# A four-stage transformer kernel on eight cores: the maxima written once and added by a matmul, work moved between engines, sums 64 wide, a new instruction order

## The edit

- The negated maxima are written once a tile, into a tile of their own (nm1, zero outside 16 rows); each score matmul (a_scores) is followed by a second one that adds them with the same stationary keys.
- The sum of absolute values of the FFN's value weights is taken on VectorE instead of ScalarE.
- The keys of tile 1 are laid out on GpSimd instead of VectorE. The residual of the first attention is a plain addition on GpSimd, with the gate folded into the row that the values are scaled by.
- The softmax sums of the latent attention (l_sums) have 64 columns, with the two batches in different rows: twice the matmuls of half the width there and in l_recips, and operations of half the width on VectorE. The selection tiles in `halves` double in size.
- One GpSimd operation fewer in e_comb.
- The positions in the queues of all engines change; the diff shows a few of them.

```diff
-HALVES = dict(sel1=4 * P, selr=PAIRS1 * P, sel3=P, cnt=PAIRS1 * 32)
+HALVES = dict(sel1=4 * P, selr=2 * PAIRS1 * P, sel3=P, cnt=2 * PAIRS1 * 32)
...
         lowrow = late[:, late_at["lowrow"]]
-        cnt = halves[:, halves_at["cnt"]].bitcast(F16).rearrange("p (a n) -> p a n", a=PAIRS1)
+        cnt = halves[:, halves_at["cnt"]].bitcast(F16).rearrange("p (s a n) -> p s a n", s=2, a=PAIRS1)
         gT = sb("gT", [P, 4])
...
+        nm1 = m1.take([2, 2 * P], F16)
...
-        rs3 = m3.take([2, P])
-        rh3 = m3.take([2, P], F16)
-        rr3 = m3.take([2, P], F16)
+        rs3 = m3.take([2, SEQ])
+        rh3 = m3.take([2, SEQ], F16)
+        rr3 = m3.take([2, SEQ], F16)
...
+                g.wait_ge(tanh_done, 1)
+                g.tensor_scalar(rowgate[:, :], rowhalf, gT[:, 0:1], None, ALU.mult).then_inc(a_vz, 1)
...
-                g.wait_ge(ld_early, 16)
-                g.wait_ge(k_lo, 2)
-                g.wait_ge(a_s, 4 * n + 4)
-                tile_keys(g, 2 + n).then_inc(a_ky, 1)
+                if n:
+                    g.wait_ge(k_lo, 2)
+                    g.wait_ge(a_s, 4 * n)
+                else:
+                    g.wait_ge(ld_early, 16)
+                    g.wait_ge(init_done, 1)
+                    g.wait_ge(k_lo, 1)
+                tile_keys(g, 1 + n).then_inc(a_ky, 1)
 
             def a_qnlow(n, p):
...
+            def a_residual(t, p):
+
+                g.wait_ge(a_att, 2 * t + 2)
+                g.tensor_tensor(xs[:, t, :], xs[:, t, :], att1[:, p].rearrange("p h i -> p (h i)"), ALU.add).then_inc(a_x, 1)
...
-                g.tensor_tensor(cres[:, p, 0], comb[:, p], cpart[:, p, 0, 0:8], ALU.subtract).then_inc(e_cc, 1)
-                g.wait_ge(e_cc, 7 * t + 4)
-                g.tensor_copy(cpart[:, p, 0:3, 8:16], cres[:, p, 0].unsqueeze(1).broadcast_to([P, 3, EXPERTS])).then_inc(e_cc, 1)
-                g.wait_ge(e_cc, 7 * t + 5)
-                g.tensor_tensor(cres[:, p, 1], cres[:, p, 0], cpart[:, p, 0, 8:16], ALU.subtract).then_inc(e_cc, 1)
-                g.wait_ge(e_cc, 7 * t + 6)
-                g.tensor_copy(cpart[:, p, 0:3, 16:24], cres[:, p, 1].unsqueeze(1).broadcast_to([P, 3, EXPERTS])).then_inc(e_cc, 1)
+                g.wait_ge(e_cc, 6 * t + 3)
+                g.tensor_tensor(cres[:, p], comb[:, p], cpart[:, p, 0, 0:8], ALU.subtract).then_inc(e_cc, 1)
+                g.wait_ge(e_cc, 6 * t + 4)
+                rest = cres[:, p].unsqueeze(1).broadcast_to([P, 3, EXPERTS])
+                g.tensor_copy(cpart[:, p, 0:3, 8:16], rest).then_inc(e_cc, 1)
+                g.wait_ge(e_cc, 6 * t + 5)
+                g.tensor_tensor(cpart[:, p, 0:3, 16:24], rest, cpart[:, p, 0:3, 8:16], ALU.subtract).then_inc(e_cc, 1)
...
 
-            def absolute_sum(k, p):
-
+            def absolute_sum(n, p):
+
+                k = 2 * n
...
                     a.wait_ge(a_s, 4 * t - 4)
-                a.activation(qM[96:112, p].rearrange("p b h g n -> p (b h) (g n)"),
-                             bank[3][0:16, 0:2 * P].unsqueeze(1).broadcast_to([16, 4, 2 * P]),
-                             ACT.Copy, scale=-1.0 / (S_Q * S_K)).then_inc(a_nm, 1)
+                if t == 0:
+                    a.wait_ge(init_done, 1)
+                a.activation(nm1[96:112, p], bank[3][0:16, 0:2 * P], ACT.Copy, scale=-1.0 / (S_Q * S_K)).then_inc(a_nm, 1)
 
             def a_exps(j):
...
                             pe.wait_ge(a_qf, t - 1)
-                        pe.wait_ge(a_kx if t < 2 else a_ky, (1, 3, 1, 2)[t])
+                        pe.wait_ge(a_ky if t else a_kx, (1, 1, 2, 3)[t])
                     elif t == 0 and j == 2:
                         pe.wait_ge(a_kx, 2)
...
                     for c in range(2):
-                        last = pe.matmul(bank[4 + j % 2][:, c * D:(c + 1) * D], kM[:, p, b, j % 2, 2 * c:2 * c + 2, :].rearrange("p k n -> p (k n)"),
-                                         qM[:, p, b, j % 2].rearrange("p g n -> p (g n)"), start=True, stop=True)
+                        into = bank[4 + j % 2][:, c * D:(c + 1) * D]
+                        kept = kM[:, p, b, j % 2, 2 * c:2 * c + 2, :].rearrange("p k n -> p (k n)")
+                        pe.matmul(into, kept, qM[:, p, b, j % 2].rearrange("p g n -> p (g n)"), start=True, stop=False)
+                        last = pe.matmul(into, kept, nm1[:, p], start=False, stop=True)
                     last.then_inc(a_s, 1)
                 return f
...
                     pe.wait_ge(ld_halves, 16)
-                for n, (r, pp, k) in enumerate((r, pp, k) for r in range(2) for pp in range(2) for k in range(4)):
-                    last = pe.matmul(bank[3][32 * k:32 * k + 32, P:2 * P], cnt[:, 4 * r + k, :],
-                                     PT3[:, p, pp, r, k * P:(k + 1) * P], start=(n < 4), stop=(n >= 12))
+                for n, (b, r, pp, k) in enumerate((b, r, pp, k) for b in range(2) for r in range(2) for pp in range(2) for k in range(4)):
+                    last = pe.matmul(bank[3][32 * k:32 * k + 32, P:P + SEQ], cnt[:, b, 4 * r + k, :],
+                                     PT3[:, p, pp, r, k * P + 64 * b:k * P + 64 * b + 64], start=(n < 4), stop=(n >= 28))
                 last.then_inc(l_sum, 1)
 
...
                         pe.wait_ge(l_tl, TILES)
-                    for k in range(4):
-                        last = pe.matmul(bank[0][:, k * P:(k + 1) * P], selr[:, 4 * c + k, :], rr3[:, p],
+                    for k in range(PAIRS1):
+                        last = pe.matmul(bank[0][:, 64 * k:64 * k + 64], selr[:, c, k, :], rr3[:, p],
                                          start=True, stop=True)
                     last.then_inc(l_rb, 1)
...
+                v.memset(nm1[:, :, :].rearrange("p a n -> p (a n)").bitcast(F32), 0.0)
...
-            def a_keys_high(t, p):
-
-                if t == 0:
-                    v.wait_ge(ld_early, 16)
-                    v.wait_ge(init_done, 1)
-                    v.wait_ge(k_lo, 1)
-                    tile_keys(v, 0, slice(0, 2)).then_inc(a_kx, 1)
-                    tile_keys(v, 0, slice(2, 4)).then_inc(a_kx, 1)
-                else:
-                    tile_keys(v, t).then_inc(a_kx, 1)
+            def a_keys_high():
+
+                v.wait_ge(ld_early, 16)
+                v.wait_ge(init_done, 1)
+                v.wait_ge(k_lo, 1)
+                tile_keys(v, 0, slice(0, 2)).then_inc(a_kx, 1)
+                tile_keys(v, 0, slice(2, 4)).then_inc(a_kx, 1)
...
+            def absolute_sum_value():
+
+                v.wait_ge(ld_w0[1], 16)
+                v.tensor_reduce(wabs[:, 1:2], wraw[:, 1], AX.X, ALU.add, apply_absolute_value=True).then_inc(q_vabs, 1)
...
-                if t == 0:
-                    v.wait_ge(tanh_done, 1)
                 v.wait_ge(a_o, t + 1)
                 v.reciprocal(rec, o[:, :, :, 8:9]).then_inc(a_att, 1)
                 v.wait_ge(a_att, 2 * t + 1)
                 att = att1[:, p].rearrange("p (k g) i -> p g k i", g=4)
+                if t >= 2:
+                    v.wait_ge(a_x, t - 1)
                 v.tensor_tensor(att, o[:, :, :, 0:8], rec.broadcast_to([P, 4, 8, 8]), ALU.mult).then_inc(a_att, 1)
-                v.wait_ge(a_att, 2 * t + 2)
-                v.scalar_tensor_tensor(xs[:, t, :], att1[:, p].rearrange("p h i -> p (h i)"), gT[:, 0:1], xs[:, t, :],
-                                       ALU.mult, ALU.add).then_inc(a_x, 1)
 
...
-                        v.reciprocal(rs3[:, p], bank[3][:, P:2 * P]).then_inc(l_rc, 1)
+                        v.reciprocal(rs3[:, p], bank[3][:, P:P + SEQ]).then_inc(l_rc, 1)
...
-                (keys_in, (2, 7)),
+                (keys_in, (3, 7)),
-                (head_query, (6, 14, 17, 19)),
+                (head_query, (9, 14, 17, 18)),
-                (head_out, (12, 16, 18, 21)),
+                (head_out, (11, 15, 19, 20)),
-                (bias_in, (5,)),
+                (bias_in, (12,)),
-                (a_keys_late, (12, 18)),
+                (a_keys_late, (8, 14, 21)),
-                (absolute_sum, (8, 14, 22)),
+                (absolute_sum, (14, 18)),
-                (keep_warm, (0, 1, 2, 3, 4, 5, 7, 8, 9, 10, 11, 14, 15, 16, 17, 18, 20, 22, 25, 26, 27, 30)),
+                (keep_warm, (0, 1, 2, 3, 4, 5, 7, 8, 9, 10, 11, 12, 15, 18, 20, 21, 22, 26, 32, 39)),
-                (a_scores(0), (28, 44, 57, 71)),
+                (a_scores(0), (27, 38, 56, 70)),
-                (a_scores(3), (34, 52, 67, 79)),
+                (a_scores(3), (33, 47, 62, 77)),
-                (u_product, (38, 73, 88, 102)),
+                (u_product, (42, 71, 86, 100)),
-                (l_recips(0), (133, 144, 155, 160)),
+                (l_recips(0), (131, 143, 151, 158)),
...
```

(170 more changed lines are left out.)

242 lines of the change are left out of this document (48 added, 194 removed).

## The computation

```python
x = x + tanh(g_xattn[0]) * gqa(ln(x), ctx, ctx)      # 32 query heads, 8 key heads, head size 8, softmax over 64
x = x + tanh(g_ffn[0])  * bit_ffn(ln(x), ...)         # w -> clip(round(w / mean|w|), -1, 1): a mean of |w| for gate, value, out
x = x + tanh(g_xattn[1]) * latent_attn(ln(x), ctx)    # 16 heads; weight chains Wq*w_kc_q*W_qr*W_kr and Wo*w_kc_kv
x = x + tanh(g_ffn[1])  * moe(ln(x), ...)             # 8 experts, top 2, 176 hidden
```

## Where the time went without the edit

| | |
|---|---|
| median of three runs | 143.19 us |
| the profiled execution | 143.28 us |
| its span (slowest core; all cores) | 141.5 us (140.3 to 141.5) |
| TensorE busy, matmuls | 126.7 us, 90%, x1854 |
| VectorE busy | 117.8 us, 83%, x281 |
| ScalarE busy | 108.7 us, 77%, x210 |
| GpSimd busy | 94.4 us, 67%, x166 |
| chain that ended last | TensorE 61%, DMA 21% |

### Profiler output for the unedited kernel

How to read it: one execution, slowest core, us unless ns; L and a number is a source line. 1 busy time by engine, 2 the same in 40 slices (tenths; PEclk the granted TensorE clock), 3 DMA queues, 4 the chain that set the end, 5 groups by cost and what they waited for, 6 DMA issues and landing times.

```text
span 141.5 us, 4774 instructions; the slowest of 8 cores (140.3 to 141.5 us)
## 1 busy us (share of the span) xinstructions
PE 126.7 (90%) x1854; PEld 96.4 (68%) x1858; DVE 117.8 (83%) x281; ACT 108.7 (77%) x210; POOL 94.4 (67%) x166
## 2 busy tenths in 40 slices
PE   0897799968989799899999899989999999999992
PEld 0354445543654566677988788857899989999981
DVE  6677978999988999989989899969998989885521
ACT  3122999999989986688769899979798985946820
POOL 3565383899376778799663737588448569588750
PEclk9999999999999999999999999999999999999999
DMA  3799999999999950000082920000000000010111
GB/s 112 155 208 299 362 332 321 251 241 359 233 266 220 288 212 8 5 0 7 0 306 107 325 87 5 0 5 0 5 2 5 2 5 0 0 44 0 42 37 37
DMA packets 4342, 17.29 MB, mean 122 GB/s; under 512 B 520, under 2 KB 1928, under 8 KB 3168
## 3 DMA queue, kind: packets, MB, share of 16 engines
q1 hardware_dynamic: 4320, 16.99, 40.8%
HBM read 16.46 MB, written 0.52 MB: 120 GB/s over the span
## 4 chain that ended last, share of the span: by engine, by line
PE 61%; DMA 21%; SPq 7%; ACT 4%; issue 3%; POOL 2%; DVE 1%; DVEq 0%
DMA arena<-in_WCO 21%; PE bank L1447 11%; PE bank L1481 10%; PE bank L1390 8%; PE bank L1273 5%; PE bank L1212 5%; PE bank L1238 3%; PE bank L1378 2%; PE bank L1070 2%; PE bank L1322 2%; POOL arena L703 2%; PE bank L1051 2%; SPq L431 2%; PE bank L1358 1%; PE bank L1080 1%
## 5 line engine op out<-in xcount | busy, mean ns | idle before, releaser
L1447 PE MATMUL bank<-arena,w1T 128*128 128x128 f16 x264 | 16.3, 219 | 0.1
L1447 PEld LDWEIGHTS bank<-arena,w1T 128*128 128x128 f16 x264 | 15.2, 98 | 0.3 <-issue 0.2
L1481 PE MATMUL bank<-w2T,arena 128*128 128x256 f16 x132 | 15.2, 272 | 0.0
L687 POOL TENSOR_TENSOR arena<-arena 128x512 f16<-128x512 f32 (+1 forms) x12 | 13.1, 1104 | 2.9 <-ACT arena L970 2.8
L212 POOL TENSOR_TENSOR arena<-arena,half 128x1 f32<-128x1 f32 x16 | 9.1, 571 | 8.9 <-DVE arena L201 8.8
L703 POOL TENSOR_TENSOR arena<-arena 128x512 f16<-128x512 f32 x8 | 9.4, 1187 | 7.5 <-ACT arena L904 7.3
L958 ACT ACTIVATE arena<-bank,late 128x128 f32<-128x128 f32 x44 | 12.7, 374 | 1.9 <-DVE arena L1867 1.5
L1481 PEld LDWEIGHTS bank<-w2T,arena 128*128 128x128 f16 x132 | 12.8, 98 | 1.4
L1649 DVE TENSOR_REDUCE arena<-bank 128x8 f32<-128x512 f32 x16 | 10.6, 684 | 2.2 <-PE bank L1117 2.2
L1273 PE MATMUL bank<-arena,wA 128*128 128x128 f16 x192 | 12.2, 219 | 0.0
L1273 PEld LDWEIGHTS bank<-arena,wA 128*128 128x128 f16 x192 | 11.3, 98 | 0.5
(11 more groups left out here) (216 smaller groups left out, 364.9 us busy)
## 6 DMA issues: line engine op xcount, KB each, us to landing
arena<-in_WCO SPq DMA_DIRECT2D x3, 1152.0 KB, 20.4
arena<-in_w SPq DMA_DIRECT2D x3, 1024.0 KB, 13.2
arena<-in_DC SPq DMA_DIRECT2D x3, 576.0 KB, 20.7
arena<-in_w1T SPq DMA_DIRECT2D x1, 1408.0 KB, 6.8
arena<-in_w2T SPq DMA_DIRECT2D x1, 1408.0 KB, 7.1
w2T<-in_WCO SPq DMA_DIRECT2D x1, 1152.0 KB, 31.0
rope<-in_rope SPq DMA_DIRECT2D x1, 640.0 KB, 24.9
w1T<-in_DC SPq DMA_DIRECT2D x1, 576.0 KB, 26.3
```

The costliest lines, as they stand in the source:

```text
L687: g.tensor_tensor(hs[:, p, 1, part], hf[:, p, part], hs[:, p, 0, part], ALU.subtract).then_inc(e_hs, 1)
L1447: last = pe.matmul(bank[HID4[(p + c) % 2]][:, (j - j0) * P:(j - j0 + 1) * P], w1T[:, wp, k, j * P:(j + 1) * P], xT4[:, p, xp, k, :], start ...
L1481: last = pe.matmul(bank[OUT4[t]][:, 0:D], hs[:, p, hp, j * P:(j + 1) * P], w2T[:, wp, j, :], start=False, stop=(j == EB - 1 and n == 2))
```

## Forecast, written ahead of the run

The prediction took ScalarE and VectorE to pace the attention between 30 and 40 us and TensorE to decide from 60 us. Its terms, -1.2 + 1.8 - 0.1 = +0.5 us on 143.2, gave 143.7 us, range 141.8 to 145.2 us.

## Measured

Run time went up by 3.8%.

The changed kernel took 148.92 us (median of 4 runs, 148.19 to 150.43), the kernel before 143.26 us: a ratio of 1.038, 95% interval 1.034 to 1.042. The forecast was 143.7 us with a range to 145.2 us; the loss is 5.7 us where 0.5 us were foreseen.

A forecast was written before the change was run, and what follows sets the result against it.

The forecast's parts named there:

- The attention ends about 1.2 us earlier: Early stage: ScalarE loses about 4.6 us, TensorE's extra matmuls eat most of the gain, so the attention ends 1.2 us earlier.
- Single maxima free 2.7 us of ScalarE, the matmuls cost 3.5 us of TensorE: Early attention: negated maxima written once save ScalarE 2.7 us; 32 extra score matmuls cost TensorE 3.5 us, fitting its idle time.
- The late stage only pays: Late stage, TensorE without gaps: narrower reciprocal spread costs 1.6 us over eight calls, doubled sums some 0.2 us more.
- Strongest way to the other side: Early stage: ScalarE's queue was the real pacer, its freed 4.6 us shorten the stage by 3 us; kernel ends at 141.9 us.
- The slower side: Whole kernel: the outcome that the changed kernel is slower than before, given a chance of 0.50.

## Review

### Why the prediction was wrong: the slowest core's gap was no term of it

The main cause: on the slowest core (core 3 of the profiled execution, 147.1 us from first to last instruction; the slowest before took 141.5 us) TensorE stood still for 3.0 us near 82 us, because its next 16 KB of instructions came late, while 2.9 MB of expert weights were being loaded, and then ran 3.4 us at half its clock, worth about 1.7 us. That is 4.7 of the 5.7 us lost. Shown: count TensorE's matmuls and weight loads from the start as records; then a new block of 256 begins at records 2235, 2491 and 3003, the gaps sit there in kernels of different content, and they end 1.29 to 1.56 us after the block's packet in 26 of 26 cases. In the changed kernel the gap vanished when the second weight load was put off: the block's packet then began within 0.4 us of TensorE's entering the block before it on seven of eight cores, instead of 1.6 to 5.4 us later. It came back 768 records further on, where that load had gone (146.75 us). Four cores of that run met no such gap and ended at 140.5 to 141.7 us, as before the change. With that load put off and cut into four pieces the gap shrank from 3.1 to at most 1.2 us in the traced execution (146.54 against 148.92 us), though in the three others some cores still show the lower mean clock, 0.988. Not shown: how the load holds a packet up. With the pieces the packet still began 2.1 to 2.6 us after TensorE had entered the block before on three cores while no expert weights were moving, so a part of the delay has another source. A kernel with no late block at all was not made.

Why the change brings it, when the profiled execution of the kernel before had none: it needs a late block and a TensorE that gets there early. The single maxima add 32 matmuls with their weight loads, all before the place of the gap, the 64-wide sums 96, some of them before it, and the first attention ends 1.0 us sooner. With the new order, TensorE came to record 2235 at 80.6 to 81.7 us on cores that did not stop there for long, and at 84.6 to 85.9 us before the change, while the block landed at 78.6 to 84.0 us and 81.6 to 83.4 us. Before the change TensorE passed that edge 1.8 to 3.3 us after the landing; it stands still when less than 1.3 to 1.6 us are left. Each part alone in the old order made gaps of 0.5 to 1.2 us (144.16 us with the maxima alone, 145.09 us with the sums alone, though there the slowest core had no gap); together and in the new order they are up to 3.1 us. That the new order has its own share isn't isolated. Putting off a load in the kernel before did nothing (143.20 us): the load alone is not the cause.

Slowest core against slowest core (3 after, 0 before), the last FFN weight matmul of the second stage starts 0.5 us earlier, the first expert matmul 2.9 us later, the last 5.6 us later. The changed kernel first:

```profile
L1229 PE MATMUL bank<-wgv,arena x32: 379/379/390, 41.5 to 61.2; 128*128 128x512 bf16 x32
...
L1464 PE MATMUL bank<-arena,w1T x264: 216/219/230, 103.5 to 136.7; 128*128 128x128 f16 x132
```

```profile
L1212 PE MATMUL bank<-wgv,arena x28: 379/379/389, 42.6 to 61.7; 128*128 128x512 bf16 x28
...
L1447 PE MATMUL bank<-arena,w1T x264: 216/219/219, 100.6 to 131.1; 128*128 128x128 f16 x132
```

Point by point:

- "The attention ends about 1.2 us earlier." Right for the middle of the cores: the last matmul of the weighted values starts at 39.2 to 41.9 us (median 39.8) and started at 40.5 to 41.7 us (median 40.7), 1.0 us earlier. But the latest core gained nothing. TensorE now waits 0.4 to 1.9 us for the load of the tile `early` on each core, which no core did before, and the cores spread out more. That counts where the slowest core is the time.

- "Single maxima free 2.7 us of ScalarE, the matmuls cost 3.5 us of TensorE." Both right. Four evacuations went from 4.0 to 1.5 us; one of 256 columns took 0.37 us, the estimate was 0.34 us. The score matmuls' busy time rose from 5.7 to 9.1 us, by 3.5 us, and with the maxima alone changed the cores without a gap lost nothing by it (140.4 and 140.6 us).

- "The late stage only pays, 1.8 us, since the weight load sets the pace." Wrong: eight matmuls of 64 columns took 0.23 us in the chain of waits, where four of 128 had taken 0.24 us; over all eight calls of the spread of the reciprocals the busy time went from 3.1 to 3.2 us (3.4 us on core 3, part of it at half clock), the sums' from 1.6 to 1.7 us. So this term of 1.8 us measured about 0.1 us. The estimate had been drawn from matmuls of 8 columns, a poor neighbour for 64.
- Missing in the sum: the experts' stage, from the start of its first matmul with the first expert weights to that of its last, takes 33.2 to 33.3 us on every core and took 30.5 to 30.6 us before, about 2.8 us longer. Of these, 1.3 us are one wait of TensorE for GpSimd's low part of the context, on every core; the rest is not assigned. The timeline of the changed kernel, core 0, shows what GpSimd met:

```profile
102.53 1.74 DVE L1903 SCALAR_TENSOR_TENSOR w2T<-arena,w2T 128x1536 f16<-128x1536 f32 x1
102.68 2.09 POOL L630 TENSOR_TENSOR late<-late,b2s 96x256 f32<-96x256 f32 x1
...
108.25 1.09 POOL L707 TENSOR_TENSOR arena<-arena 128x512 f16<-128x512 f32 x1 [1.47 <-ACT arena L936]
...
111.28 1.48 DVE L1903 SCALAR_TENSOR_TENSOR w2T<-arena,w2T 128x1280 f16<-128x1280 f32 x1
111.32 2.39 POOL L707 TENSOR_TENSOR arena<-arena 128x512 f16<-128x512 f32 x1
...
113.86 1.36 PE L1407 MATMUL bank<-wB,arena 128*128 128x256 f16 x11 [1.31 <-POOL arena L707]
```

  The same subtraction took 1.09 us alone and 2.39 us begun 0.04 us after a VectorE operation of 1.48 us with two inputs from the on-chip memory; the other pair's GpSimd operation took 0.64 us alone (at 96.5 us) and 2.09 us here. The Trainium skill, "SBUF — State Buffer", section "SBUF: two separate sides", has VectorE, with two such inputs, and GpSimd hold a shared port pair one at a time; the trace agrees in both pairs of rows. No run put the two apart, so that the new order's meeting is the cause of this wait is read from the trace, not tested.
- "Strongest way to the other side: the early stage 3 us shorter, 141.9 us." It did not come: 1.0 us at the attention's end, and the first expert matmul at 97.4 to 98.6 us on the three cores with no gap or the smallest (0, 2 and 5), where the median before was 99.6 us. The slower side had no such sentence, and the range, to 145.2 us, had no room for a wait that is in no row of the kernel before.

So the step that failed is the sum: it added durations of instructions, and neither when TensorE would need new instructions, nor when a bulk load would be in their way, was a term. That missing term measured 4.7 us of the 5.7. Two more steps were wrong and partly cancelled: the late matmuls' 1.8 us measured 0.1 us, and the experts' 2.8 us were not in the sum. Cores without a gap ended near the forecast's +0.5 us (on average 141.1 us in the run with the load put off, 140.7 us before the change), which is in part luck for this reason. What remains of the loss, about 1 us, is the experts' 2.8 us less the 1.8 us that the stages before had gained on the slowest core; it was not isolated.

### What to carry to other kernels

When a change adds many short instructions to the engine that bounds a kernel, look at the packets of the instruction queue and at the bulk loads that run at that time, and leave room for both; an "issue" wait inside one function, at the same instruction in several kernels, is the sign. Look at all cores first: a busy table of one core can't show a wait that strikes another core each time. Moving a bulk load moved the gap to the next place where load and block met, and gave 2.2 us; moving it and cutting it into pieces that wait for each other gave 2.4 us, so what the pieces add isn't shown. Compare slowest core with slowest, or median with median: core 0 was the slowest before and the fastest after, and core 0 against core 0 would have shown an early stage 2.1 us shorter instead of 1.0 us. Where a kernel writes one operation as two lines, count the busy time of both together.

### What the runs showed of the hardware

- TensorE went on 1.29 to 1.56 us after the end of the packet with its next 16 KB of instructions, in 26 gaps of six kernels (1.2 to 1.6 us in eleven more, earlier ones).
- Such a packet took 0.9 to 1.5 us in the changed kernel, and up to 2.4 us amid the load that was put off in the kernel before. It began 1.6 to 5.4 us after TensorE had entered the block before while the expert weights were moving, and within 0.4 us of that on seven of eight cores when they were not.
- After 2.95 us of idleness TensorE was granted 0.50 of its clock for 3.4 us; after gaps of 1.3 to 2.3 us on three other cores of the changed kernel it stayed at full clock.
- Halving the columns of a matmul with its own 128x128 weights, from 128 to 64, and doubling their number left the busy time nearly as it was: 3.1 us for 32, 3.2 us for 64. Adding 32 matmuls of 256 columns with the same weights to 32 that took turns with them raised it from 5.7 to 9.1 us.
